# A vision tower layer on one core: negated attention scores, and GpSimd's weight subtractions in four pieces

## The chip, the cores and the metric

The kernel runs on one core of a Trainium2 chip. A core has five engines that work at the same time: TensorE (matrix products, written PE in the profile, its weight loads PEld), VectorE (DVE), ScalarE (ACT), GpSimd (POOL) and SyncE (SP, which here only starts transfers). The metric is the time of one execution on the device in microseconds, the median of several runs.

## What is computed

Eight images go through an edge filter, attention inside heads and a layer of eight experts. In short:

```python
h = edge(x)                                   # (8, 256, 256): two 3x3 filters, |.|, halved sum
xh = layernorm(h).reshape(8, 16, 16, 256)     # 16 heads of 16 rows in each image
q, k, v = xh @ Wq.T + bq, xh @ Wk.T + bk, xh @ Wv.T + bv
h = h + (softmax(q @ k.T) @ v).reshape(8, 256, 256)
n = layernorm(h)
p, e = top_k(softmax(n @ Wg.T), 2);  p = p / (p.sum(-1) + 1e-9)
for i in range(8):                            # a row counts only for its two experts
    a, b = split(n @ W1[i].T + b1[i], 2)
    h = h + weight_of(i) * ((a * sigmoid(b)) @ Wo.T + bo)
```

## The kernel before

The work runs in three stages, and each engine has its own program, written out by hand, with semaphores between the engines. The order inside an engine is the order of its code.

**Image stage** (to about 180 us). One image is a step. Eleven steps overlap four phases of neighbouring images: step s filters image s, projects and scores image s - 1, finishes attention of s - 2 and routes s - 3. VectorE's step contains, in this order near its end: the masked scores (L986, two instructions, one for each half of 128 rows, which add the mask to the scores in PSUM and also give each row's maximum `smax`), a wait for them, the negation of two columns L989 (`nsmax`, which releases ScalarE's exponentials L533), the normalisation L801 of the new image (two instructions from SBUF to SBUF, with mean and deviation per row; its result is what TensorE transposes first in the next step, L1204), `add_bias` L888 (two instructions with two inputs in SBUF, from step 3 on; the residual of image s - 3 is then stored) and the addition of the bias of v (L1002). In the last step with a new image L801 stands ahead of L986. ScalarE moves q and k out of PSUM with their biases (L524, four instructions an image).

**W1 and its halves.** The products with the experts' weights W1 are made with each operand split into a high and a low part. W1 comes in 16 chunks of 128 x 1024, two for each expert. The high part is a copy (on ScalarE, or on GpSimd at L673 for the last five chunks), the low part is GpSimd's subtraction of the high part from the loaded chunk (L620 in `split_low`). Eight chunks are made one per step of the image stage, right after GpSimd has made the reciprocal deviations of the new image (L629, L632) that L801 waits for. The other eight follow in a row behind the image stage; there each chunk's load (L648) waits for an earlier chunk's subtraction.

**Expert stage** (about 180 to 299 us). Rows are sorted by expert into 39 tiles of 128. For each tile TensorE transposes (L1273) and multiplies (L1288, 12 products); VectorE splits the transposed rows (L1062), adds the biases (L1070, L1072) and multiplies by ScalarE's sigmoid (L1077, both inputs in SBUF). Two buffers are used in turn: TensorE's next tile but one waits for L1062 and for the reads L1070 and L1072, and these stand behind L1077 in VectorE's queue.

**Combination** (to the end). GpSimd gathers each row's two results (L704), and the last product with Wo follows.

Of the kernel before, what the change touches and what calls it, by code (L numbers as in the profile page):

```python
# [21 lines left out]
F32 = mybir.dt.float32  # L22
# [4 lines left out]
ALU = mybir.AluOpType  # L27
ACT = mybir.ActivationFunctionType
AX = mybir.AxisListType

P = 128
IMAGES, CHANNELS, SIZE = 8, 3, 256
D = 256
KD = D // P
TILES_IN_IMAGE = SIZE // P
TILES = IMAGES * TILES_IN_IMAGE
HEAD = SIZE // 16
EXPERTS, TOP = 8, 2
H = 512
# [7 lines left out]
NEVER = -3.0e38  # L47


C_ID, C_MASK, C_IOTA, C_BASE, C_SEL, C_TILE = 0, 128, 256, 264, 272, 274  # L50
# [5 lines left out]
def shape_constants():  # L56
    import numpy as np
    c = np.zeros((P, C_ALL), np.float32)
    r = np.arange(P)
    c[:, C_ID:C_ID + P] = np.eye(P)  # L60
    c[:, C_UP:C_UP + P] = r[:, None] == r[None, :] - 1
    c[:, C_DOWN:C_DOWN + P] = r[:, None] == r[None, :] + 1
    c[:, C_MASK:C_MASK + P] = np.where(r[:, None] // HEAD == r[None, :] // HEAD, 0.0, NEVER)
    c[:, C_BEFORE:C_BEFORE + P] = r[:, None] < r[None, :]
    c[:, C_IOTA:C_IOTA + EXPERTS] = np.arange(EXPERTS)
    c[:, C_BASE:C_BASE + EXPERTS] = np.arange(EXPERTS) * REGION
    c[:9, C_SEL] = [1, 1, 1, 0, 0, 0, 1, 1, 1]
    c[:9, C_SEL + 1] = [0, 0, 0, 1, 1, 1, 0, 0, 0]
    c[:, C_TILE:C_TILE + MAX_TILES] = np.arange(MAX_TILES)
    return c  # L70
# [8 lines left out]
def _build(nc, ctx, x, scharr, wqT, wkT, wvT, bq, bk, bv, wgT, w1T, b1, woT, bo, consts, zeros, out):  # L79
    ds = bass.ds  # L80

    def sb(name, shape, dt=F32):
        return ctx.enter_context(nc.sbuf_tensor(name, shape, dt))
# [10 lines left out]
    def sem(name):  # L94
# [15 lines left out]
    w1_hi, res_in, top1 = overlaid(("w1_hi", EXPERTS * WE, F32R), ("res_in", TILES * D, F32), ("top1", TILES * H, F32))  # L110
    w1_lo, top2, result_all, weighed_all = overlaid(
        ("w1_lo", EXPERTS * WE, F32R), ("top2", TILES * H, F32), ("result", NB * D, F32), ("weighed", NB * H, F32))
# [34 lines left out]
    masked = work[:, 5120:5376].rearrange("p (t w) -> p t w", t=2)  # L147
# [22 lines left out]
    bv_all = sb("bv_all", [P, D])  # L170
    bo_all = sb("bo_all", [P, D])
    bqk = sb("bqk", [P, 2 * KD])
    wg_sb = sb("wg_sb", [P, KD, EXPERTS])
    taps = sb("taps", [P, 18])
    htap = sb("htap", [9, 4, 6])
# [3 lines left out]
    vare = sb("vare", [P, 2, 2])  # L179
    rstd = sb("rstd", [P, 2, 2])  # L180
    neg_half = sb("neg_half", [P, 2])
    smax = sb("smax", [P, 2])
    nsmax = sb("nsmax", [P, 2])
    ssum = sb("ssum", [P, 2])
    srec = sb("srec", [P, 2])
# [52 lines left out]

    S = {n: sem(n) for n in (
        "consts_in taps_in halo_taps_in qkv_in small_in regions_zeroed pads_set bf_set "  # L240
        "before_made bands_made bands_split halo_made qkv_hi qkv_split band_hi "
        "gray_first gray_made gray_hi_made gray_split conv_done edge_made h_made "
        "mv1_made rstd1_made xn1_made xT_done xT_hi_made xT_split q_done k_done v_done q_made k_made v_made "
        "s_done masked_made probs_made pT_done pT_made pv_done srec_made h2_made mv2_made rstd2_made xn2_made "
# [18 lines left out]
    STEPS = IMAGES + 3  # L263
    CHUNKS = EXPERTS * KD
    BY_POOL = IMAGES + 3
    EARLY = IMAGES

    def live(u):
# [166 lines left out]
    def _(act):  # L435
# [48 lines left out]
        for s in range(STEPS):  # L484
            if live(s + 1):
                gray_first(s + 1)
            if live(s - 1):
                u = s - 1
# [5 lines left out]
            if live(s - 2):  # L494
                u = s - 2
# [19 lines left out]
                split_high(s, stage[:, s % NS, :], stage_in[s % NS], 16 * (s // NS + 1))  # L515
            if live(s - 1):
                u = s - 1
                act.wait_ge(S["small_in"], 80)
                for n, (done, made, ps, dst) in enumerate((("q_done", "q_made", ps_q, qT), ("k_done", "k_made", ps_k, kT))):
                    act.wait_ge(S[done], u + 1)  # L520
                    if u >= 1:
                        act.wait_ge(S["s_done"], u)
                    for m in range(KD):
                        act.activation(dst[:, m], ps[:, m * SIZE:(m + 1) * SIZE], ACT.Identity,  # L524
                                       bias=bqk[:, n * KD + m:n * KD + m + 1]).then_inc(S[made], 1)
            if live(s - 1):
                u = s - 1
                act.wait_ge(S["masked_made"], u + 1)
                if u >= 1:
                    act.wait_ge(S["pT_done"], u)  # L530
                    act.wait_ge(S["srec_made"], u)
                for t in range(2):
                    act.activation(probs[:, t], masked[:, t], ACT.Exp, bias=nsmax[:, t:t + 1],  # L533
                                   accum_out=ssum[:, t:t + 1]).then_inc(S["probs_made"], 1)
            if live(s - 2):
                u = s - 2
# [79 lines left out]
    def _(pool):  # L616
        def split_low(c, staged):
            pool.wait_ge(S["w1_hi_made"], c + 1)
            cols = slice(c * 2 * H, (c + 1) * 2 * H)
            pool.tensor_tensor(w1_lo[:, cols], staged, w1_hi[:, cols].bitcast(F32), ALU.subtract)\  # L620
                .then_inc(S["w1_lo_made"], 1)

        steps = 0

# [85 lines left out]
    def _(dve):  # L710
# [11 lines left out]
        def step(ins):  # L722

            mark(ins)
            settle()
# [178 lines left out]
        for s in range(STEPS):  # L904
# [75 lines left out]
            if live(s - 1):  # L980
                u = s - 1
                dve.wait_ge(S["s_done"], u + 1)
                if u >= 1:
                    dve.wait_ge(S["probs_made"], 2 * u)
                for t in range(2):
                    last = dve.tensor_tensor_reduce(masked[:, t], ps_s[:, t * P:(t + 1) * P], cst[:, C_MASK:C_MASK + P],  # L986
                                                    1.0, NEVER, ALU.add, ALU.max, smax[:, t:t + 1])
                step(last)
                dve.tensor_scalar(nsmax[:, :], smax[:, :], -1.0, None, ALU.mult).then_inc(S["masked_made"], 1)  # L989
            if new and live(s + 1):  # L990
                if s >= 1:
                    dve.wait_ge(S["xT_done"], s)
# [370 lines left out]
```

## Time and profile before

| | |
|---|---|
| median of 3 runs | 356.65 us (355.91 to 357.85) |
| profiled execution, from its first to its last instruction | 353.9 us |
| TensorE busy | 287.5 us (81%) |
| VectorE busy | 263.7 us (75%) |
| GpSimd busy | 136.4 us (39%) |
| ScalarE busy | 122.9 us (35%) |

The profile comes from one execution. Busy time contains the time for which an instruction has begun and is held; so the length of one instruction, beside others of its kind, tells whether it was held. A chain of waits follows the work that ended last back to the start and says who was waited for.

### The profile page before, as it was taken

The numbers are of one execution on the slowest core, as the hardware profiler recorded it, in microseconds if no ns is written. First come the engines' busy times: TensorE is split into PE (matmuls) and PEld (weight loads), VectorE is DVE, ScalarE is ACT, GpSimd is POOL, SyncE is SP. The second block draws the span as 40 slices with busy tenths as digits, with TensorE's granted clock in tenths as the row PEclk, the third lists the DMA queues.
The fourth block names the chain that finished last, engine by engine and source line by source line (L and its number), as shares of the span: only waits on it lengthen the run. The fifth ranks groups of instructions, "written<-read, shape, count | busy, mean of one in ns | idle before, by whom it ended". The sixth has DMA issues, their size and how long they took to land.

```text
span 353.9 us, 6983 instructions
## 1 busy us (share of the span) xinstructions
PE 287.5 (81%) x1667; PEld 245.3 (69%) x1668; DVE 263.7 (75%) x713; ACT 122.9 (35%) x257; POOL 136.4 (39%) x149
## 2 busy tenths in 40 slices
PE   0378999999899894943059789999999999768896
PEld 0267988979789893932047557788888888568775
DVE  4914567898999967568928998787878788866764
ACT  1421454534526432222032223223333334354542
POOL 0003304155555455464748967200000000677760
PEclk9995999999999998575559999999999999989999
DMA  7464064154642230569946746833353333588782
GB/s 215 125 208 139 16 193 135 64 169 169 203 135 92 63 120 30 161 231 296 346 130 178 208 172 201 299 112 135 130 194 130 136 131 121 169 279 258 244 263 94
DMA packets 34260, 59.24 MB, mean 167 GB/s; under 512 B 5071, under 2 KB 22239, under 8 KB 33887
## 3 DMA queue, kind: packets, MB, share of 16 engines
q1 hardware_dynamic: 26640, 39.18, 33.4%
q0 software_dynamic: 6016, 18.88, 17.6%
q10 hardware_dynamic: 1583, 0.94, 1.0%
q8 instruction: 9, 0.15, 0.2%
q14 instruction: 12, 0.10, 0.1%
HBM read 40.22 MB, written 22.41 MB: 177 GB/s over the span
## 4 chain that ended last, share of the span: by engine, by line
PE 50%; DVE 17%; issue 11%; DMA 9%; POOL 9%; ACT 1%; SPq 1%; DVEq 0%; ACTq 0%; POOLq 0%
PE bank L1288 29%; PE bank L1149 7%; POOL top L704 5%; PE bank L1161 2%; DMA rows_in<-work,place_i 2%; DVE stats L788 2%; DMA top<-rows_gated,gated_i 2%; PE bank L1273 2%; PE bank L1154 2%; POOL rows_in L642 2%; PE bank L1320 2%; POOL rstd L632 2%; DVE work L929 1%; DVE work L801 1%; PE bank L1204 1%
## 5 line engine op out<-in xcount | busy, mean ns | idle before, releaser
L1288 PE MATMUL bank<-w_hi,xT 128*128 x312 | 107.2, 408 | 4.8 <-DVE xT L1062 4.8
L1288 PEld LDWEIGHTS bank<-w_hi,xT 128*128 128x128 f32 x312 | 59.6, 191 | 18.7 <-issue 7.1
L1288 PE MATMUL bank<-w_lo,xT 128*128 x156 | 61.8, 396 | 0.0
L1149 PE MATMUL bank<-w_lo,front_w 128*128 128x256 f32 x288 | 47.9, 317 | 15.0 <-DVE w_lo L762 15.0
L564 ACT ACTIVATE work<-work 128x512 f32<-128x512 f32 x39 | 24.6, 632 | 84.7 <-DVE work L1070 84.7
L1149 PEld LDWEIGHTS bank<-w_lo,front_w 128*128 128x128 f32 x288 | 41.4, 215 | 17.3 <-issue 13.4
L642 POOL DMA_INDIRECT rows_in<-work,place_i x32 | 32.5, 1016 | 32.3 <-DVE place_i L901 25.0
L1077 DVE TENSOR_TENSOR work<-work 128x512 f32<-128x512 f32 x39 | 36.4, 934 | 3.9 <-ACT work L564 1.0
L1072 DVE TENSOR_TENSOR work<-bank,shared 128x512 f32<-128x512 f32 x39 | 26.9, 689 | 11.5 <-PE bank L1288 10.6
L704 POOL DMA_INDIRECT top<-rows_gated,gated_i x32 | 31.3, 978 | 9.6 <-issue 9.1
L1288 PEld LDWEIGHTS bank<-w_lo,xT 128*128 128x128 f32 x156 | 30.0, 192 | 5.2
L1070 DVE TENSOR_TENSOR work<-bank,shared 128x512 f32<-128x512 f32 x39 | 26.9, 689 | 8.7 <-issue 4.6
L697 POOL TENSOR_TENSOR vare<-neg_half 128x2 f32<-128x2 f32 x2 | 0.9, 427 | 78.4 <-DMA rows_gated<-work 78.4
L629 POOL TENSOR_SCALAR vare<-mv 128x2 f32<-128x2 f32 x16 | 3.5, 221 | 71.3 <-DVE mv L794 71.3
L1161 PE MATMUL bank<-xT,front_w 128*128 128x256 f32 x192 | 27.9, 307 | 0.0
L1273 PE MATMUL bank<-cst,work 128*128 128x128 f32 x78 | 15.3, 281 | 14.2 <-DMA work<-rows_in 13.7
L1161 PEld LDWEIGHTS bank<-xT,front_w 128*128 128x128 f32 x192 | 26.3, 209 | 0.4
L1273 PEld LDWEIGHTS bank<-cst,work 128*128 128x128 f32 x78 | 10.6, 143 | 20.3 <-issue 15.8
L1104 DVE SCALAR_TENSOR_TENSOR weighed<-top,weight 128x512 f32<-128x512 f32 (+1 forms) x16 | 12.0, 753 | 11.6 <-DMA top<-rows_gated,gated_i 8.7
L1062 DVE TENSOR_TENSOR xT<-bank,xT 128x256 fp32r<-128x256 f32 x39 | 16.2, 417 | 4.0 <-ACT xT L557 4.0
L620 POOL TENSOR_TENSOR w_lo<-shared,w_hi 128x1024 fp32r<-128x1024 f32 x8 | 18.9, 2368 | 0.0
L533 ACT ACTIVATE work<-work,nsmax 128x128 f32<-128x128 f32 x16 | 6.3, 394 | 33.8 <-DVE nsmax L989 33.8
(158 smaller groups left out, 516.2 us busy)
## 6 DMA issues: line engine op xcount, KB each, us to landing
rows_gated<-work SPq DMA_DIRECT2D x39, 256.0 KB, 2.0
shared<-x SPq DMA_DIRECT2D x8, 768.0 KB, 6.4
work<-rows_in SPq DMA_DIRECT2D x38, 128.0 KB, 2.0
shared<-w1T SPq DMA_DIRECT2D x8, 512.0 KB, 3.8
shared<-b SPq DMA_DIRECT2D x8, 512.0 KB, 6.1
resid<-work SPq DMA_DIRECT2D x8, 256.0 KB, 2.4
work<-w1T POOLq DMA_DIRECT2D x4, 512.0 KB, 4.4
late<-w1T POOLq DMA_DIRECT2D x4, 512.0 KB, 4.5
```

Source lines behind the costliest of these rows:

```text
L564: act.activation(e_sig[:, p], e_b[:, p], ACT.Sigmoid).then_inc(S["e_sig_made"], 1)
L620: pool.tensor_tensor(w1_lo[:, cols], staged, w1_hi[:, cols].bitcast(F32), ALU.subtract)\
L642: pool.indirect_dma_start(rows_in, bass.IndirectOffsetOnAxis(ap=place_i[:, 2 * u + t, k:k + 1], axis=0), xn2[:, u % 2, t, :], None).then_i ...
L704: pool.indirect_dma_start(rows[:, t * H:(t + 1) * H], None, rows_gated[0:MAX_TILES * P, :], bass.IndirectOffsetOnAxis(ap=gated_i[:, t, k:k ...
L1062: dve.tensor_tensor(xT_e[:, p, 1], ps_et[p][:, 0:KD * P].rearrange("p (k n) -> p k n", k=KD), xT_e[:, p, 0].bitcast(F32), ALU.subtract).th ...
L1070: dve.tensor_tensor(e_b[:, p], ps_b[p][:, :], b1_all[:, ds(off + H, H)], ALU.add).then_inc(S["e_b_made"], 1)
L1072: dve.tensor_tensor(e_a[:, p], ps_a[p][:, :], b1_all[:, ds(off, H)], ALU.add).then_inc(S["e_a_read"], 1)
L1077: dve.tensor_tensor(e_out[:, p], e_a[:, p], e_sig[:, p], ALU.mult).then_inc(S["e_out_made"], 1)
L1149: pe.matmul(dst, band[:, g, 3 * k + dx, :], (gray_hi, gray_lo)[f][:, t, dx:dx + SIZE], start=(n == 0), stop=False)
L1161: last = pe.matmul(ps[:, m * SIZE:(m + 1) * SIZE], wqkv[w][:, g, k, m * P:(m + 1) * P], xT_f[:, f, k, :], start=(n == 0), stop=(n == 3 * K ...
L1273: last = pe.transpose(ps_et[p][:, k * P:(k + 1) * P], e_in[:, p, k * P:(k + 1) * P], ident)
L1288: last = pe.matmul(ps[:, :], xT_e[:, p, g, k, :], (w1_hi, w1_lo)[f][:, ds(off + k * 2 * H + col, H)], start=(n == 0), stop=(n == 3 * KD - 1))
```

## The change

The scores are formed with the opposite sign: ScalarE evacuates q with scale -1 and a bias -bq that it makes once (`neg_bq`, at image 0, with a wait for it). The mask is positive, VectorE takes the minimum of the masked negated scores, which is the negated maximum of the scores, and this is the bias of the exponential as it stands; the exponential reads its input with scale -1. The negation L989 and the wait between it and L986 are removed, and the masked scores now release ScalarE. GpSimd's subtraction of a chunk is issued as four instructions of 128 x 256 in place of one of 128 x 1024; the last one signals.

```diff
-    c[:, C_MASK:C_MASK + P] = np.where(r[:, None] // HEAD == r[None, :] // HEAD, 0.0, NEVER)
+    c[:, C_MASK:C_MASK + P] = np.where(r[:, None] // HEAD == r[None, :] // HEAD, 0.0, -NEVER)
...
+    PIECES = 4
...
-                act.wait_ge(S["small_in"], 80)
+                if u == 0:
+                    act.wait_ge(S["small_in"], 80)
+                    act.activation(neg_bq[:, :], bqk[:, 0:KD], ACT.Copy, scale=-1.0).then_inc(S["neg_bq_made"], 1)
+                    act.wait_ge(S["neg_bq_made"], 1)
...
+                        bias = neg_bq[:, m:m + 1] if n == 0 else bqk[:, KD + m:KD + m + 1]
                         act.activation(dst[:, m], ps[:, m * SIZE:(m + 1) * SIZE], ACT.Identity,
-                                       bias=bqk[:, n * KD + m:n * KD + m + 1]).then_inc(S[made], 1)
+                                       bias=bias, scale=(-1.0, 1.0)[n]).then_inc(S[made], 1)
...
-                    act.activation(probs[:, t], masked[:, t], ACT.Exp, bias=nsmax[:, t:t + 1],
+                    act.activation(probs[:, t], masked[:, t], ACT.Exp, bias=nsmax[:, t:t + 1], scale=-1.0,
                                    accum_out=ssum[:, t:t + 1]).then_inc(S["probs_made"], 1)
...
             pool.wait_ge(S["w1_hi_made"], c + 1)
-            cols = slice(c * 2 * H, (c + 1) * 2 * H)
-            pool.tensor_tensor(w1_lo[:, cols], staged, w1_hi[:, cols].bitcast(F32), ALU.subtract)\
-                .then_inc(S["w1_lo_made"], 1)
+            for n in range(PIECES):
+                part = slice(n * 2 * H // PIECES, (n + 1) * 2 * H // PIECES)
+                cols = slice(c * 2 * H + part.start, c * 2 * H + part.stop)
+                last = pool.tensor_tensor(w1_lo[:, cols], staged[:, part], w1_hi[:, cols].bitcast(F32), ALU.subtract)
+            last.then_inc(S["w1_lo_made"], 1)
...
-                                                    1.0, NEVER, ALU.add, ALU.max, smax[:, t:t + 1])
-                step(last)
-                dve.tensor_scalar(nsmax[:, :], smax[:, :], -1.0, None, ALU.mult).then_inc(S["masked_made"], 1)
+                                                    1.0, -NEVER, ALU.add, ALU.min, nsmax[:, t:t + 1])
+                last.then_inc(S["masked_made"], 1)
```

## Rows read from the trace of the kernel before

**Rows 1.** The page, part 4: shares of the chain that ended last, by engine.

```profile
PE 50%; DVE 17%; issue 11%; DMA 9%; POOL 9%; ACT 1%; SPq 1%; DVEq 0%; ACTq 0%; POOLq 0%
```

**Rows 2.** One step: stretch, length, busy of five engines (instructions), clock, DMA share, GB/s.

```profile
91.04:106.42 15.38, 14.44 (x108) 13.22 (x109) 14.23 (x56) 7.08 (x18) 8.29 (x9) 1.00 0.51 164
```

**Rows 3.** Timeline of its end: start us, us, engine, line, operation [idle before].

```profile
102.65 0.72 POOL L632 TENSOR_TENSOR rstd<-vare,neg_half 128x2 f32<-128x2 f32 x1
...
102.98 0.16 DVE L876 TENSOR_TENSOR earlier<-earlier,hit 128x8 bf16<-128x8 bf16 x1
...
103.32 2.38 POOL L620 TENSOR_TENSOR w_lo<-shared,w_hi 128x1024 fp32r<-128x1024 f32 x1
...
103.67 2.06 DVE L989 TENSOR_SCALAR nsmax<-smax 128x2 f32<-128x2 f32 x1
...
105.64 0.72 DVE L801 TENSOR_SCALAR shared<-work,mv,rstd 128x256 f32<-128x256 f32 x2
...
106.29 0.87 DVE L888 SCALAR_TENSOR_TENSOR work<-bo_all,wsum,work 128x256 f32<-128x256 f32 x2
...
106.42 0.66 PE L1204 MATMUL bank<-cst,shared 128*128 128x128 f32 x4 [0.94 <-DVE shared L801]
```

**Rows 4.** Groups by line (busy us, mean ns); L989: ns min/median/max, first and last start.

```profile
L620 POOL TENSOR_TENSOR w_lo<-shared,w_hi 128x1024 fp32r<-128x1024 f32 x8 | 18.9, 2368 | 0.0
...
L688 POOL TENSOR_TENSOR rstd<-neg_half 128x2 f32<-128x2 f32 x1 | 0.2, 193 | 4.2 <-PE bank L1288 4.2
...
L989 DVE TENSOR_SCALAR nsmax<-smax x8: 169/1180/2115, 43.9 to 151.8; 128x2 f32<-128x2 f32 x8
```

**Rows 5.** Timeline of the last normalisation, and the group of all first transposes.

```profile
134.07 2.35 POOL L620 TENSOR_TENSOR w_lo<-shared,w_hi 128x1024 fp32r<-128x1024 f32 x1
134.22 2.67 DVE L801 TENSOR_SCALAR shared<-work,mv,rstd 128x256 f32<-128x256 f32 x2 [0.26 <-POOL rstd L632]
...
136.95 0.44 PE L1204 MATMUL bank<-cst,shared 128*128 128x128 f32 x2 [3.67 <-DVE shared L801]
...
L1204 PE MATMUL bank<-cst,shared 128*128 128x128 f32 x32 | 5.7, 305 | 8.0 <-DVE shared L801 8.0
```

**Rows 6.** Timeline of the expert stage, VectorE and GpSimd.

```profile
198.18 1.05 POOL L673 CAST w_hi<-late 128x1024 fp32r<-128x1024 f32 x1
199.31 2.39 POOL L620 TENSOR_TENSOR w_lo<-late,w_hi 128x1024 fp32r<-128x1024 f32 x1
...
199.56 2.70 DVE L1077 TENSOR_TENSOR work<-work 128x512 f32<-128x512 f32 x1 [0.16 <-DVE work L1072]
...
212.48 0.69 DVE L1077 TENSOR_TENSOR work<-work 128x512 f32<-128x512 f32 x1 [0.34 <-ACT work L564]
```

**Rows 7.** The chain in order of time (start us, us): three tiles' products, eight and one apart.

```profile
187.36 2.74 PE bank L1288 x12
...
217.71 2.75 PE bank L1288 x12
...
220.68 2.75 PE bank L1288 x12
```

**Rows 8.** Timeline of image 0: second evacuation of q and k, scores.

```profile
41.06 0.84 ACT L524 ACTIVATE work<-bank,bqk 128x256 f32<-128x256 f32 x2 [0.28 <-PE bank L1161]
...
42.30 1.06 PE L1249 MATMUL bank<-work 128*128 128x128 f32 x8
```

**Rows 9.** Timeline: the projections of q and k in a regular step and behind the pause.

```profile
96.52 3.22 PE L1161 MATMUL bank<-xT,front_w 128*128 128x256 f32 x24
...
143.15 5.47 PE L1161 MATMUL bank<-xT,front_w 128*128 128x256 f32 x24
```

**Rows 10.** Timeline behind the image stage: a scatter's trigger, a small tensor_scalar, the next subtraction.

```profile
172.14 0.96 POOL L642 DMA_INDIRECT rows_in<-work,place_i  x1 [0.30 <-issue]
...
172.60 2.92 DVE L1036 TENSOR_SCALAR work<-work 1x39 f32<-1x39 f32 x1
173.13 2.35 POOL L620 TENSOR_TENSOR w_lo<-work,w_hi 128x1024 fp32r<-128x1024 f32 x1
```

More of the change, by code:

```diff
@@ L172, in _build @@
     bqk = sb("bqk", [P, 2 * KD])
+    neg_bq = sb("neg_bq", [P, KD])
     wg_sb = sb("wg_sb", [P, KD, EXPERTS])
@@ L181, in _build @@
     neg_half = sb("neg_half", [P, 2])
-    smax = sb("smax", [P, 2])
     nsmax = sb("nsmax", [P, 2])
@@ L240, in _build @@
         "consts_in taps_in halo_taps_in qkv_in small_in regions_zeroed pads_set bf_set "
-        "before_made bands_made bands_split halo_made qkv_hi qkv_split band_hi "
+        "neg_bq_made before_made bands_made bands_split halo_made qkv_hi qkv_split band_hi "
         "gray_first gray_made gray_hi_made gray_split conv_done edge_made h_made "
```

## Prediction, made before the changed kernel was run

> **What bounds the kernel now.** I read the page's chain first: TensorE holds half of it and VectorE 17% [rows 1]. That is a mean over unlike stages, so the next view is the timeline, stage by stage. In the image stage (one image per step, regular steps of 15.38 us) TensorE is busy for 14.44 us of a step at full clock [rows 2]; the rest is one pause of 0.94 us, ahead of the transposes L1204, which wait for the normalised rows of L801 [rows 3]. The timeline of such a step shows why L801 is late. GpSimd starts its W1 subtraction L620 at 103.32 and ends at 105.70. VectorE comes to the two-column negation L989 at 103.67 and ends it at 105.73, 0.03 us behind the subtraction: 2.06 us where the fastest of these instructions takes 0.17 [rows 3, 4]. A tensor_scalar whose operands all lie in SBUF thus stands still while GpSimd streams. L989 isn't special: at 134.22 L801 itself, which there comes ahead of L989, is the victim, 2.67 us for the pair, and TensorE pauses for 3.67 us [rows 5]. In the expert stage the same happens to the product L1077 (two SBUF inputs): 2.70 us beside L620, 0.69 later on, when GpSimd has no chunk left [rows 6].
>
> **The change, part by part.**
>
> *The negation L989 and the wait ahead of it go.* This alone gives little. L801 then arrives at about 103.67 and is held as L989 was. Its pair would end 0.47 us behind the subtraction, as at 134 (134.07 + 2.35 = 136.42, pair done at 136.89) [rows 5], instead of 0.66 (105.70 to 106.36) [rows 3]: 0.19 us a step.
>
> *The subtraction in four pieces* decides the sum. A piece lasts between 2.37 / 4 = 0.59 us (nothing fixed) and 2.18 / 4 + 0.19 = 0.74 (the two-column subtraction-sized L688 taken as all fixed) [rows 4]; I take 0.65. No row of before shows a GpSimd instruction followed by its like while VectorE waits, so whether VectorE gets in between is the open question. My forecast is that it does. Then, in the step of rows 3, piece 1 ends at 103.97. If L801's two instructions go through together they are done at 103.97 + 0.47 = 104.44; if a piece slips in between, at 105.09. Before it was 106.36. Both are over 0.94 us earlier, so TensorE becomes the bound of the step and no more than its pause is won. The pauses ahead of L1204 sum to 8.0 us; without the 3.67 of the last, 4.33 are left, over five steps [rows 5]. The lower bound comes from L888, next on VectorE and also with two SBUF inputs: if each of its two instructions waits for a piece as well, it ends at 105.09 + 2 x 0.65 + 0.87 less about 0.13 for each instruction that has started before its port is free (L1077: 0.56 us behind the subtraction's end, 0.69 alone [rows 6]), so at 107.0, against 107.16. Then VectorE is hardly ahead for the next step and a step wins some 0.2 us, five of them 1.0. I take 3.0, nearer to the upper end, as a part of the pieces will be over by then.
>
> At 134 no convolution covers the pause. The pair would end at 134.07 + 0.65 + 0.47 = 135.19 or, with a piece between, 135.84, against 136.89: 1.05 to 1.70, taken as 1.3. There and at the last image L989 is not held, and the exponentials wait for it; its 0.17 us goes [rows 4], from the chain once: 0.2 with its wait.
>
> In the expert stage eight tiles take 217.71 - 187.36 = 30.35 us, while the next takes 2.97 [rows 7]; 30.35 - 8 x 2.97 = 6.6 us are lost, beside the last six subtractions. L1077 now waits up to 2.70 - 0.69 = 2.0 us; in pieces at most 0.65, or 1.05 behind the copy L673, which stays whole [rows 6]. What is left of the loss is between nothing and about 0.3 us for each of some ten tiles (GpSimd's stage gets longer): the gain is 3.6 to 6.6, taken as 4.8. All later work follows TensorE, so this gain stays.
>
> *What GpSimd pays.* Per chunk 0 to 3 x 0.19 us for the extra pieces, and the VectorE work let in. Beside the image stage this is hidden: GpSimd is busy for 8.29 of 15.38 us [rows 2]. In the expert stage the late chunks belong to experts 4 to 7, whose tiles (39 for eight experts) come after the first sixteen or so; if that cover failed, each chunk would hold TensorE by what it is late.
>
> *What ScalarE gets.* One negation of two columns at image 0 and a wait for it; behind it in ScalarE's queue stand the evacuations L524 of q and k, and TensorE's score products wait for these. Its price lies between nothing and one evacuation, 0.42. The evacuations end at 41.06 + 0.84 = 41.90 and the scores start at 42.30 [rows 8], so the 0.40 between hides it; uncovered it would cost up to 0.42 once. The sign in 16 evacuations of q and in 16 exponentials adds no instruction, and minimum for maximum none; nothing taken.
>
> *The clock.* Behind the 3.67 us pause the 24 projections L1161 take 5.47 us, in a regular step 3.22 [rows 9]: TensorE is at the lower clock of 1.2 GHz. A pause of about 2.4 us might keep the clock at 2.4: 0 to 2.25 us of gain, nothing taken, since over 2 us of pause are left.
>
> The Trainium skill, page "SBUF — State Buffer", section "Who interferes with whom", says that such a pair of engines shares one port pair, which the first to come holds for a whole instruction while the other fully blocks. L989 agrees (0.03 us behind the subtraction's end [rows 3]). "Whole instruction" the trace doesn't bear out for a short GpSimd one: L876, with two SBUF inputs, runs in 0.16 us in the midst of L632 [rows 3]. By that rule a wait ends with a piece, which is the forecast.
>
> **The sum.** 3.0 + 1.3 + 0.2 + 4.8 = 9.3 us. The profiled execution's span is 353.9, so 344.6 after; the median of the runs is 2.75 us above that span (launch and end, which nothing here touches), so 356.65 - 9.3 = 347.3. With the ends (1.0 + 1.05 + 0 + 3.6 = 5.7, and 4.33 + 1.7 + 0.2 + 6.6 + 2.25 = 15.1) the forecast's own range is 341.6 to 351.
>
> **Rivals.**
>
> *GpSimd keeps the port through all four pieces (slower).* For it: a GpSimd instruction starts before the one ahead of it has ended (L620 at 103.32, L632 until 103.37 [rows 3]), so the port may never be seen free. And the small tensor_scalar L1036 waits from 172.60 past the end of a DMA trigger at 173.10; the subtraction then starts at 173.13 and L1036 ends at 175.52, 0.04 behind it [rows 10]: a waiting VectorE was passed over at a boundary. Against it: L876 above, and that a DMA trigger is no streaming read. The Trainium skill, page "GPSIMD Engine Reference", section "2.1 Instruction dispatch", speaks for this rival: consecutive Pool instructions are no barrier, a core goes on to the next one as soon as its share is done. Its price: with o us for each extra piece, five steps change by 3o - 0.19, the step at 134 by 3o, six tiles by 3o: 36o - 0.95. From o = 0.03 on it is slower; at the 0.19 of L688 it is 5.9 us, at 0.12 it is 3.4: 360.0 us.
>
> *Only the expert stage gains.* VectorE gets in, but L888 waits for pieces three and four, the residual's store and the next edge sum behind it come no earlier, and the image stage wins nothing. L1077 alone between pieces speaks for a gain there in any case: about 3.6 + 1.05 = 4.6, so 352.0.
>
> *The change doesn't do what it says.* The pieces cost nothing but give nothing (o = 0): L801 takes L989's place, 0.95 us, 355.7.
>
> **How the numbers follow.** Forecast 0.58 (347.3), only the expert stage 0.12 (352.0), GpSimd keeps the port 0.22 (360.0), no effect 0.08 (355.7). About 0.5% (1.8 us) is what a measurement of this kernel can tell from no change. Faster by more: 0.58 + 0.10 = 0.68. Slower by more: 0.21, nearly all of the second-last case. Within: 0.11. The range from 341.6 to 360.0 takes in the forecast, the two mild cases and half of the slower one.
>
> **What would show it.** If right: L801 of a regular step starts right behind L986 and its pair lasts 0.9 to 1.6 us; the pause ahead of L1204 is gone and steps are 14.5 to 15.1 us; L1077 lasts 0.7 to 1.7 us between 187 and 218, and tiles there come every 3.0 to 3.3 us. If VectorE is passed over, L801's pair lasts 2.6 us or more and ends just behind the fourth piece, and L1077 still takes over 2.3. If pieces show 0.8 us or more each, I have mis-sized them. The prediction fails in another way if TensorE isn't the bound of a step once L801 is early, for instance because the edge sums, held by the residual's store, come late.

## The result and the profile after

The changed kernel takes 347.06 us (median of 4 runs, 345.31 to 348.11), the kernel before, measured beside it, 357.25 us (355.91 to 358.02): ratio 0.9715 with an interval of 0.9679 to 0.9752. The prediction was 347.3 us. The profiled execution has a span of 345.9 us against 353.9.

The page of the changed kernel, its head, its busy times and the shares of its chain by engine, which answer to [rows 1]:

```profile
span 345.9 us, 7024 instructions
...
PE 288.2 (83%) x1667; PEld 247.4 (72%) x1668; DVE 251.6 (73%) x705; ACT 124.0 (36%) x258; POOL 149.3 (43%) x197
...
PE 49%; DVE 15%; DMA 14%; POOL 10%; issue 7%; SPq 2%; ACT 1%; DVEq 0%; POOLq 0%; ACTq 0%
```

VectorE is busy for 12.1 us less (263.7 to 251.6), though it has only eight instructions fewer: time in which it was held is gone. GpSimd pays 12.9 us more (136.4 to 149.3). On the chain DMA rises from 9% to 14%. The scatter `rows_in<-work,place_i` is part of that (2.3% to 3.8% of the span): this transfer has become something to wait for in the image stage. Most of the rest lies behind that stage, and e1, which cuts nothing, has 13% too.

One step of the image stage, in the columns of [rows 2], and its end in order of time, as in [rows 3] (L627 is the subtraction, L808 the normalisation, L895 `add_bias`, L1210 the first transposes, L908 the place numbers, that is where each row goes among the rows sorted by expert, L649 the triggers of the scatter, the transfer that writes the rows there):

```profile
89.63:104.45 14.82, 14.53 (x109) 13.24 (x108) 13.59 (x55) 7.29 (x18) 9.37 (x13) 1.00 0.52 172
```

```profile
102.76 0.75 POOL L627 TENSOR_TENSOR w_lo<-shared,w_hi 128x256 fp32r<-128x256 f32 x1
...
102.98 0.68 DVE L808 TENSOR_SCALAR shared<-work,mv,rstd 128x256 f32<-128x256 f32 x1
...
103.45 1.53 POOL L627 TENSOR_TENSOR w_lo<-shared,w_hi 128x256 fp32r<-128x256 f32 x2
103.58 0.82 DVE L808 TENSOR_SCALAR shared<-work,mv,rstd 128x256 f32<-128x256 f32 x1
...
104.32 1.82 DVE L895 SCALAR_TENSOR_TENSOR work<-bo_all,wsum,work 128x256 f32<-128x256 f32 x2
...
104.45 0.66 PE L1210 MATMUL bank<-cst,shared 128*128 128x128 f32 x4 [0.30 <-DVE shared L808]
...
107.31 0.17 DVE L908 CAST place_i<-place_f 128x4 int32<-128x4 f32 x1
...
107.77 1.06 POOL L649 DMA_INDIRECT rows_in<-work,place_i  x1 [1.91 <-DVE place_i L908]
```

VectorE does get in between two pieces, one instruction at a time. The first piece runs from 102.76 to 103.51. The first L808 begins at 102.98, is held, and ends at 103.66; unhindered it takes some 0.4 us. The second piece starts at 103.45, ahead of the second L808, which again waits for a piece. So it goes on in turns: piece, L808, piece, L808, piece, L895, piece, L895. TensorE's pause falls from 0.94 us to 0.30.

The forms of the instructions that were cut or held (ns: least, median, most) and the group of all first transposes, for [rows 4, 5]:

```profile
L627 POOL TENSOR_TENSOR w_lo<-shared,w_hi x32: 713/774/916, 30.0 to 134.3; 128x256 fp32r<-128x256 f32 x32
...
L1083 DVE TENSOR_TENSOR work<-work x39: 691/693/1609, 184.8 to 300.0; 128x512 f32<-128x512 f32 x39
```

```profile
L1210 PE MATMUL bank<-cst,shared 128*128 128x128 f32 x32 | 6.2, 324 | 3.6 <-DVE shared L808 3.6
```

The pauses ahead of the transposes fall from 8.0 us to 3.6, of which 3.01 stand at the last image, whose timeline is:

```profile
132.10 3.06 POOL L627 TENSOR_TENSOR w_lo<-shared,w_hi 128x256 fp32r<-128x256 f32 x4
132.25 1.46 DVE L808 TENSOR_SCALAR shared<-work,mv,rstd 128x256 f32<-128x256 f32 x2 [0.26 <-POOL rstd L639]
...
133.77 1.11 PE L1210 MATMUL bank<-cst,shared 128*128 128x128 f32 x4 [3.01 <-DVE shared L808]
```

In the expert stage the longest product (L1083, two inputs in SBUF) falls from 2.70 us to 1.61. The chain there, for [rows 7], and the longest wait, for [rows 6] (L680 is the copy of the high part):

```profile
184.35 2.77 PE bank L1294 x12
...
209.03 2.77 PE bank L1294 x12
212.02 2.78 PE bank L1294 x12
```

```profile
190.67 0.57 POOL L655 DMA_DIRECT2D late<-w1T  x1 [0.30 <-POOL w_lo L627]
191.23 1.06 POOL L680 CAST w_hi<-work 128x1024 fp32r<-128x1024 f32 x1
191.23 1.61 DVE L1083 TENSOR_TENSOR work<-work 128x512 f32<-128x512 f32 x1 [0.32 <-ACT work L569]
```

Eight tiles take 209.03 - 184.35 = 24.68 us where they took 30.35, and 8 x 2.97 would be 23.8. What is left stands mostly behind the copy, which was not cut.

**Where the time went.** I cut every profile at the same events: the first transposes of the first and of the eighth image, the products with W1 of the first and of the 36th tile (from the timeline of TensorE and the chain; the last three of the 39 tiles take another 8.8 us in every kernel and stand in the column to the end). The table has all kernels of this study (us):

| kernel | until first transposes | first to eighth transposes | to first expert product | first to 36th tile | to the end | span |
|---|---|---|---|---|---|---|
| before | 32.94 | 104.01 | 45.27 | 113.61 | 58.07 | 353.9 |
| after | 34.33 | 99.44 | 44.71 | 109.01 | 58.41 | 345.9 |
| e1 negated only | 32.70 | 103.09 | 43.47 | 113.92 | 58.6 | 351.8 |
| e2 pieces only | 34.51 | 100.30 | 44.65 | 107.87 | 59.1 | 346.4 |
| e3 late pieces | 34.92 | 103.24 | 43.83 | 109.16 | 59.1 | 350.2 |
| e4 early pieces | 33.01 | 99.43 | 43.28 | 114.13 | 57.8 | 347.6 |
| e5 two pieces | 34.62 | 101.92 | 43.80 | 109.58 | 58.4 | 348.3 |
| e6 eight pieces | 32.93 | 97.54 | 43.89 | 107.90 | 58.7 | 341.0 |
| e7 subtract later | 32.45 | 98.50 | 45.45 | 109.22 | 58.8 | 344.4 |
| e8 and copies | 32.88 | 98.62 | 44.82 | 107.88 | 57.9 | 342.1 |
| e9 sixteen pieces | 34.31 | 101.10 | 44.32 | 109.00 | 59.3 | 348.0 |
| e10 eight, negation kept | 32.89 | 97.46 | 44.82 | 108.53 | 58.8 | 342.5 |
| e11 later, eight | 33.65 | 101.44 | 45.15 | 108.27 | 60.1 | 348.6 |
| e12 places first | 32.59 | 98.43 | 43.14 | 108.79 | 59.5 | 342.4 |

Against before, after wins 4.57 us in the image steps, 0.56 behind them and 4.60 in the tiles, and gives back 1.39 at the start and 0.34 at the end: 8.00 us of span. The 1.39 is not the change's: the first column goes from 32.45 to 34.92 with no order by edit; kernels with whole early subtractions have 32.70 (e1) and 34.92 (e3), with cut ones 33.01 (e4) and 34.33 (after). The columns in the middle, not the totals, tell what an edit does, and not equally well: the image steps agree within 0.15 us between kernels with the same early subtractions (after and e4, e1 and e3), the tiles of kernels with the same late ones differ by up to 1.35 (e2 and e7), and the column behind the steps goes from 43.14 to 45.45 with no order by edit.

### The profile page after: what moved, and what is told of

Same layout as the page of the kernel before. It is cut to its first block, busy times and chain, and to the rows that moved or that the text cites. A ratio compares the mean times of both kernels' runs of the same rounds, so it can differ in the third digit from the quotient of the medians.

```text
span 345.9 us, 7024 instructions
## 1 busy us (share of the span) xinstructions
PE 288.2 (83%) x1667; PEld 247.4 (72%) x1668; DVE 251.6 (73%) x705; ACT 124.0 (36%) x258; POOL 149.3 (43%) x197
## 4 chain that ended last, share of the span: by engine, by line
PE 49%; DVE 15%; DMA 14%; POOL 10%; issue 7%; SPq 2%; ACT 1%; DVEq 0%; POOLq 0%; ACTq 0%
PE bank L1294 28%; PE bank L1155 6%; POOL rows_in L649 5%; POOL top L711 5%; DMA top<-rows_gated,gated_i 4%; DMA rows_in<-work,place_i 4%; PE bank L1167 3%; PE bank L1279 3%; DMA work<-rows_in 2%; DVE work L895 2%; PE bank L1326 2%; PE bank L1160 2%; DVE work L808 1%; DVE shared L808 1%; PE bank L1244 1%
## 5 line engine op out<-in xcount | busy, mean ns | idle before, releaser
L1155 PE MATMUL bank<-w_lo,front_w 128*128 128x256 f32 x288 | 48.9, 322 | 14.9 <-DVE w_lo L769 14.9
L1155 PEld LDWEIGHTS bank<-w_lo,front_w 128*128 128x128 f32 x288 | 42.2, 219 | 17.4 <-issue 13.5
L649 POOL DMA_INDIRECT rows_in<-work,place_i x32 | 33.7, 1052 | 25.5 <-DVE place_i L908 18.2
L1083 DVE TENSOR_TENSOR work<-work 128x512 f32<-128x512 f32 x39 | 29.7, 762 | 3.6 <-DVE work L1078 0.3
L1167 PE MATMUL bank<-xT,front_w 128*128 128x256 f32 x192 | 27.1, 300 | 0.0
L1167 PEld LDWEIGHTS bank<-xT,front_w 128*128 128x128 f32 x192 | 25.5, 203 | 0.4
L627 POOL TENSOR_TENSOR w_lo<-shared,w_hi 128x256 fp32r<-128x256 f32 x32 | 24.0, 781 | 0.0
L461 ACT ACTIVATE shared<-bank 128x512 f32<-128x512 f32 x16 | 9.6, 601 | 23.1 <-PE bank L1160 23.1
```

What stands on the lines that cost most here:

```text
L627: last = pool.tensor_tensor(w1_lo[:, cols], staged[:, part], w1_hi[:, cols].bitcast(F32), ALU.subtract)
L649: pool.indirect_dma_start(rows_in, bass.IndirectOffsetOnAxis(ap=place_i[:, 2 * u + t, k:k + 1], axis=0), xn2[:, u % 2, t, :], None).then_i ...
L1083: dve.tensor_tensor(e_out[:, p], e_a[:, p], e_sig[:, p], ALU.mult).then_inc(S["e_out_made"], 1)
L1155: pe.matmul(dst, band[:, g, 3 * k + dx, :], (gray_hi, gray_lo)[f][:, t, dx:dx + SIZE], start=(n == 0), stop=False)
L1167: last = pe.matmul(ps[:, m * SIZE:(m + 1) * SIZE], wqkv[w][:, g, k, m * P:(m + 1) * P], xT_f[:, f, k, :], start=(n == 0), stop=(n == 3 * K ...
```

## The experiments

**Which part does it.** Four kernels take the change apart. e1 keeps the negated scores and cuts nothing:

```diff
-    PIECES = 4
+    PIECES = 1
```

> The negated scores alone, the subtractions whole. If a held VectorE instruction is let in only when a whole GpSimd instruction has ended, the normalisation takes the place of the removed negation: its pair lasts 2.5 to 2.7 us and ends 0.47 us behind the subtraction, 0.19 us earlier in a step than before, about 1 us in all: ratio to the kernel before 0.995 to 1.00. The expert stage is as before (eight tiles in 30.3 us). If the removed operation itself carries the gain of the image stage, that stage gains 4 us here too and the ratio is 0.985 to 0.99.

Measured: ratio 0.995 [0.9925, 0.9976]. The image steps win 104.01 - 103.09 = 0.92 us, the tiles nothing. The normalisation L808 takes the negation's place behind the whole subtraction, where its pair would otherwise take 0.72:

```profile
102.54 2.39 POOL L627 TENSOR_TENSOR w_lo<-shared,w_hi 128x1024 fp32r<-128x1024 f32 x1
...
102.77 2.63 DVE L808 TENSOR_SCALAR shared<-work,mv,rstd 128x256 f32<-128x256 f32 x2
```

e2 is the kernel before with only the subtraction cut into four, the negation of two columns kept:

```diff
-            pool.tensor_tensor(w1_lo[:, cols], staged, w1_hi[:, cols].bitcast(F32), ALU.subtract)\
-                .then_inc(S["w1_lo_made"], 1)
+            for n in range(PIECES):
...
+            last.then_inc(S["w1_lo_made"], 1)
```

> The pieces alone, the negation and its wait stay. If each VectorE instruction that meets the port waits for one piece, the negation takes piece 1 (0.6 to 0.8 us in place of 2.06), the two normalisations pieces 2 and 3, and the first residual addition piece 4; the normalised rows come 0.3 to 0.6 us earlier than in the kernel before and some 0.75 us later than in the changed one, so the image stage gains 1 to 3 us of its 4.5. The expert stage gains its whole 5.7 us. Ratio 0.975 to 0.983. If the negation is what matters, no gain in the image stage: 0.984 to 0.987.

Measured: 0.9724 [0.9678, 0.9771], better than expected and not to be told from the whole change. Its image steps win 3.71 us, where 1 to 3 were expected. Its timeline has the negation (L992) at 0.42 us in place of the 2.06 of [rows 3]; the normalised rows are done 2.32 us behind the subtraction's start (105.78 against 103.46), in after 1.64:

```profile
103.46 2.91 POOL L623 TENSOR_TENSOR w_lo<-shared,w_hi 128x256 fp32r<-128x256 f32 x4
103.81 0.42 DVE L992 TENSOR_SCALAR nsmax<-smax 128x2 f32<-128x2 f32 x1
104.14 1.64 DVE L804 TENSOR_SCALAR shared<-work,mv,rstd 128x256 f32<-128x256 f32 x2
...
105.84 0.33 PE L1207 MATMUL bank<-cst,shared 128*128 128x128 f32 x1 [0.61 <-DVE shared L804]
```

In the image steps the negation's removal is worth 100.30 - 99.44 = 0.86 us beside the pieces, about the 0.92 that it is worth alone. It isn't the same gain: alone it is 0.18 to 0.24 in each of the four regular steps from the third on, beside the pieces 0.68 in one step (14.37 against 15.05) and about 0.2 in others, and the last step gives 0.54 back. It doesn't show in the totals because e2's tiles took 1.14 us less than those of after. That is within what tiles with four late pieces spread over (107.87 to 109.22 in the table); that it comes from where copies and products happen to meet is argued, not shown.

e3 and e4 cut only the eight late chunks, or only the eight early ones:

```diff
-    PIECES = 4
+    EARLY_PIECES, LATE_PIECES = 1, 4
...
+            PIECES = EARLY_PIECES if c < EARLY else LATE_PIECES
```

> Negated scores; only the eight chunks behind the image stage are subtracted in pieces. Expected: the expert stage as in the changed kernel (eight tiles in about 24.7 us, 5.7 us gained), the image stage as with the negated scores alone (1 us): ratio 0.980 to 0.984. If the stages' gains don't add up (a later start of the gathers, a load that is hidden anyway), the ratio lies nearer to 1.

> Negated scores; only the eight chunks of the image stage are subtracted in pieces. Expected: steps of 14.85 us and the normalisation's pair at 1.4 us as in the changed kernel, the product of the expert stage held for up to 2.0 us as before (eight tiles in 30 us): 4.5 to 5 us gained, ratio 0.985 to 0.988. The rival, that the pieces matter only in the expert stage, gives 0.995 or more.

Measured: 0.9841 [0.9804, 0.9879] and 0.9885 [0.9833, 0.9936]; e4 has 4 and 1 in place of 1 and 4. Both lie a hair above the expected range, which their intervals cover. The table shows the two parts apart: e3 has the image steps of e1 (103.24) and the tiles of after (109.16, 4.76 less than e1), e4 the image steps of after (99.43, 3.66 less than e1) and the tiles of before (114.13).

**How short a piece.** The whole change with two, eight and sixteen pieces (`PIECES = 2`, `8`, `16`).

> The changed kernel with two pieces of 512 columns. A piece should last about 1.3 us. If every held VectorE instruction waits for the end of the piece in progress and a next piece then goes ahead of the next one, the normalisation's pair waits for both pieces and lasts about 2.5 us, nearly as long as before, and the residual additions are free; the image stage then gains 1 to 2 us only. In the expert stage the product waits for at most 1.3 us: 3 to 5 us gained. Ratio 0.981 to 0.988, above the changed kernel's 0.972.

> The changed kernel with eight pieces of 128 columns. With some 0.14 us more for each extra piece (four unhindered pieces take 2.80 us, one 2.38) a piece lasts 0.42 us and a chunk 3.4. The normalisation's pair then waits twice for up to 0.42 us and lasts 0.9 to 1.0 us in place of 1.41, the residual additions 1.3 to 1.4 in place of 1.82: 0.8 to 0.9 us earlier for the gather's row numbers in each step. If the step still hangs on these, it falls from 14.85 to 14.5 us, 1 to 2 us less in all, ratio 0.967 to 0.972; if the extra instructions cost more than they give, 0.973 or more.

> The whole change with sixteen pieces of 128 x 64 for a chunk. An unhindered subtraction takes 2.38 us in one instruction, 2.80 in four, 3.45 in eight, so about 4.6 in sixteen. Theory (VectorE waits for the piece in progress, each further instruction costs GpSimd some 0.15 us, and TensorE bounds the steps from eight pieces on): steps stay at 14.37 us, the expert stage is as with eight, ratio 0.960 to 0.967. Rival 1 (shorter waits go on paying): 0.955 or less. Rival 2 (GpSimd's late chunks now come too late and TensorE waits for them): 0.970 or more, and a pause of TensorE ahead of a product with the low parts.

Measured: 0.9816 [0.9785, 0.9846] with two, 0.9639 [0.9598, 0.9681] with eight, 0.9802 [0.976, 0.9844] with sixteen. Two came out as expected, eight better than expected. From one piece to eight the image steps fall without a break (103.09, 101.92, 99.44, 97.54). With eight, TensorE never pauses in a regular step; the windows of two of them:

```profile
88.32:102.69 14.37, 14.37 (x109) 13.22 (x108) 13.00 (x55) 7.21 (x18) 9.78 (x17) 1.00 0.55 176
102.69:117.07 14.38, 14.38 (x110) 13.23 (x109) 12.66 (x55) 6.81 (x17) 9.43 (x16) 1.00 0.25 85
```

With sixteen they rise to 101.10, and the theory as put down for e9 is wrong. Its rival 2, that late chunks come too late, isn't what happened either: the tiles take 109.00, as with four. The loss is in the image stage, in GpSimd's own queue. The timelines of GpSimd and VectorE with sixteen pieces, and with eight:

```profile
104.47 5.89 POOL L627 TENSOR_TENSOR w_lo<-shared,w_hi 128x64 fp32r<-128x64 f32 x16
...
107.81 0.28 DVE L908 CAST place_i<-place_f 128x4 int32<-128x4 f32 x1
...
110.53 1.06 POOL L649 DMA_INDIRECT rows_in<-work,place_i  x1 [0.17 <-issue]
```

```profile
100.59 3.87 POOL L627 TENSOR_TENSOR w_lo<-shared,w_hi 128x128 fp32r<-128x128 f32 x8
...
104.35 0.17 DVE L908 CAST place_i<-place_f 128x4 int32<-128x4 f32 x1
...
104.81 1.06 POOL L649 DMA_INDIRECT rows_in<-work,place_i  x1 [0.34 <-DVE place_i L908]
```

The scatter's triggers stand behind the subtraction on GpSimd. With eight pieces the subtraction is done at 104.46, 0.06 us ahead of the place numbers; with sixteen at 110.36, when the place numbers had been there since 108.09. The steps become 15.49 us.

**What sets the step of 14.84 us with four pieces.** The chain of the changed kernel, in order of time, no longer goes through the residual's store, on which the chain of before waits in the step of [rows 3]:

```profile
107.18 3.53 DMA resid<-work
```

In the chain of after the scatter stands there:

```profile
104.40 1.75 DVE work L895 x2
106.14 0.60 DVE work L1008
...
107.77 1.06 POOL rows_in L649
...
112.16 2.40 DMA rows_in<-work,place_i
...
114.59 0.74 DVE work L808 x2
```

`add_bias`, held twice, delays the bias of v (L1008) and the place numbers; these release the scatter, and the second normalisation writes the rows that an earlier scatter reads, so it waits until that has landed: 0.75 to 0.96 us in four steps of after (at 84.88, 99.74, 114.59 and 129.08), in none of these steps before. If this sets the step, the place numbers must go first. e12:

```diff
-            if gated and s < STEPS - 1:
-                add_bias(s - 3)
...
             if gated and new:
                 topk_places(s - 3)
+            if gated and s < STEPS - 1:
+                add_bias(s - 3)
```

> The whole change with four pieces, and on VectorE the residual's two instructions stand behind the place numbers instead of ahead of the bias of v. Theory (the image step of 14.85 us is set by the scatter: held residual, bias of v, place numbers, four scatter triggers, their landing, the second normalisation, which writes the rows that the scatter reads): the place numbers come 0.9 to 1.7 us earlier, the steps fall to 14.4 us, 97 us from the first to the eighth transposes against 99.44, ratio 0.963 to 0.967. Rival (the residual's store, which the edge sums of the next image wait for, is as late as the scatter): steps stay at 14.8 us or get longer, ratio 0.970 or more.

Measured: 0.9647 [0.9603, 0.9691]. Place numbers are ready 3.40 us behind the subtraction's start (104.35 against 100.95) where they took 4.72 (107.48 against 102.76). Regular steps are 14.39, 14.69 and 14.45 us where after has 14.38, 14.82 and 14.84. That is part of what was expected: 98.43 us for the image steps, not 97. In the longer step the scatter is waited for again (it lands 3.86 us after the start of its last trigger, in after 2.40; why it takes longer here isn't shown), and the timeline shows the rival's wait beside it, ahead of the edge sums L817:

```profile
92.95 0.76 DVE L817 TENSOR_TENSOR work<-shared 128x256 f32<-128x256 f32 x2 [0.52 <-DMA resid<-work]
...
97.93 0.41 DVE L808 TENSOR_SCALAR work<-work,mv,rstd 128x256 f32<-128x256 f32 x1 [0.52 <-DMA rows_in<-work,place_i]
```

Both theories thus hold in part: the scatter set the step, and once it goes first, the residual's store, now later, is as late as the scatter.

**Out of the way altogether.** e7 cuts only late chunks (in four) and lets GpSimd begin an early subtraction when the normalised rows and the residual are made; e8 also cuts the late copies into four; e11 is e7 with eight pieces for all chunks.

```diff
             if s < EARLY:
+                pool.wait_ge(S["xn1_made"], s + 1)
+                if s >= 3:
+                    pool.wait_ge(S["res_made"], 2 * (s - 2))
                 split_low(s, stage[:, s % NS, :])
```

> Negated scores, late chunks in pieces; in the image stage the subtraction stays whole but waits until VectorE has written the normalised rows and added the residual's bias. If it is only the port that holds VectorE there, its pair of normalisations lasts 0.72 us and its additions 0.87, as alone, the pause of TensorE ahead of the transposes goes, and steps are TensorE's own 14.5 us: 2 us less than the changed kernel, 0.964 to 0.970. What speaks against it: the subtraction now ends about 1.5 us later and pushes the scatter's triggers, or meets VectorE's grey sums behind; then nothing is won and the ratio is 0.972 to 0.978.

> The same, and GpSimd's five copies of late chunks also in four pieces. In the changed kernel two products of the expert stage still last 1.44 and 1.61 us, behind such a copy; if the copy holds the port like the subtraction, they fall below 1.0 and the 0.9 us that eight tiles lose there goes, for 0.3 to 0.6 us more on GpSimd for each copy. 0 to 0.9 us less than the run with later subtractions alone.

> The whole change with eight pieces, and in the image stage GpSimd begins a chunk's subtraction only when the new image is normalised and the residual is made. Theory (TensorE bounds the steps with eight pieces already, so the later start has nothing left to win there; only the last step's pause can change): 97.0 to 98.0 us from the first to the eighth transposes, ratio 0.960 to 0.967, the same as eight pieces alone. Rival (held instructions still cost in the image stage): 96.5 us or less, 0.958 or less. Rival (the later subtraction holds the place numbers instead): steps of 14.6 us or more, 0.968 or more.

Measured: 0.9662 [0.9615, 0.9709], 0.9723 [0.9689, 0.9757] and 0.9846 [0.9802, 0.989]. e7 came out in its expected range, though not by its theory: the image steps are 0.94 us shorter than in after, not 2, and the sixth is still 14.85 us. Its timeline shows who is held once the normalisation (here L812) and `add_bias` are out of reach: the two-input place numbers (L909), 1.85 us where 0.19 is usual, and behind them the scatter.

```profile
102.65 2.39 POOL L628 TENSOR_TENSOR w_lo<-shared,w_hi 128x1024 fp32r<-128x1024 f32 x1 [1.84 <-DVE shared L812]
...
103.23 1.85 DVE L909 TENSOR_TENSOR placed<-chosen_all,place 128x32 f32<-128x32 bf16 x1
...
105.80 1.06 POOL L650 DMA_INDIRECT rows_in<-work,place_i  x1 [0.76 <-DVE place_i L912]
```

e8 is inconclusive: its profiled tiles are 1.34 us shorter than e7's, its median isn't lower. Its products did not fall below 1.0 us as expected: the longest lasts 1.41 (at 190.90), begun beside the first piece of a copy and let in only when the third had ended (191.76). e11 missed in the direction of its second rival, by another way: the place numbers are held little, but the longer subtraction, begun later, ends later than they do (109.65, place numbers 106.55) and the scatter stands behind it, as GpSimd's timeline shows:

```profile
105.19 4.46 POOL L628 TENSOR_TENSOR w_lo<-shared,w_hi 128x128 fp32r<-128x128 f32 x8 [1.83 <-DVE shared L812]
109.82 1.06 POOL L650 DMA_INDIRECT rows_in<-work,place_i  x1 [0.17 <-issue]
```

**Is the negation still worth anything?** e10 is e2 with eight pieces.

> The kernel before with only the subtraction cut, into eight pieces; the scores stay positive and the negation of two columns stays. With four pieces the negation costs the image stage 0.86 us (100.30 against 99.44 us from the first to the eighth transposes). Theory (with eight pieces the normalised rows lie some 0.5 us ahead of TensorE, and the negation with its wait of about 0.3 us fits in there): steps of 14.4 us, 97.6 to 98.1 us from the first to the eighth transposes, where the whole change with eight pieces has 97.54; ratio 0.962 to 0.968. Rival (the negation is on the path as before): 98.4 us or more, steps of 14.5 or more.

Measured: 0.9695 [0.9662, 0.9728], a little outside the expected range, but the image steps decide, and they are as the theory has them: 14.37 us each, 97.46 in all, where the negated scores have 97.54. The negation (L992) waits little (ns: 169, 174, 487 for least, median, most), and TensorE no longer waits for the rows behind it:

```profile
L992 DVE TENSOR_SCALAR nsmax<-smax x8: 169/174/487, 43.8 to 145.1; 128x2 f32<-128x2 f32 x8
```

With eight pieces the first half of the change brings nothing in the image steps. Whether it brings anything elsewhere isn't shown: the intervals of e6 and e10 overlap.

**The fastest** are eight pieces (0.9639 [0.9598, 0.9681]) and places first with four (0.9647 [0.9603, 0.9691]); the intervals touch that of the change (0.9679 to 0.9752) at most by 0.0012.

## Why the prediction came out as it did

**VectorE gets in at the end of a piece: right.** The prediction's second case, a piece between the two L808, is what happens: they end 1.64 us behind the subtraction's start, where the prediction's numbers gave 105.09 - 103.32 = 1.77. The rule that I cited, from the Trainium skill, page "SBUF — State Buffer", section "Who interferes with whom", has a wait end with the instruction that holds the ports, and the order of pieces and L808 above agrees. The first rival (GpSimd keeps the ports through all four) is wrong for the pieces of four that the forecast is about; that it isn't wrong everywhere is shown at the end. Its first piece of evidence, that a piece is recorded as starting 0.06 us before its forerunner ends, is still seen (103.45 against 103.51), and VectorE gets in there all the same.

**The negation's removal alone, 0.95 us: right.** 0.92 in e1, 0.18 to 0.24 in each of four steps where 0.19 was forecast. "Only the expert stage gains" and "no effect" are refuted by 99.44 against 104.01.

**Five steps, 3.0 us: too small, inside its bounds, and by another path than forecast.** The steps from the second to the sixth win 0.78, 0.95, 1.00, 0.56 and 0.54, together 3.83. The first three win the whole pause, the other two only part of it: the prediction's lower bound was worked out from `add_bias` waiting for pieces three and four, and it does wait, but what that delays is not the residual's store, as the prediction's rival and its last sign had it, but the place numbers and the scatter.

**The step at 134, 1.3 us (1.05 to 1.70): wrong, 0.67.** The term itself was sized rightly: L808 is done 133.71 - 132.10 = 1.61 us behind the subtraction's start, where it took 136.89 - 134.07 = 2.82, a gain of 1.21. What the step leaves out is that the start of the subtraction comes later by the wait for the scatter: 12.81 us behind the seventh transposes (132.10 - 119.29) where it was 12.27 (134.07 - 121.80). 1.21 - 0.54 = 0.67. e12 shows the cause: with the scatter earlier the distance is back at 12.26 (129.35 - 117.09) and the step is 13.93 us, 1.22 less than the 15.15 of before.

**The expert stage, 4.8 us: right.** 4.60 from the first to the 36th tile, 4.76 by e3 against e1. Eight tiles alone win 5.67; 0.73 of it goes back in the first tile (184.35 - 178.48 = 5.87 us against 187.36 - 182.22 = 5.14), where the products themselves take 5.48 us against 4.93, TensorE being at the lower of its two clocks for longer (mean granted clock 0.50 against 0.58). What is left of the waits stands behind the copy, as the prediction had it: the longest product, 1.61, stays under its 0.69 + 1.05.

**A piece, 0.65 us: too small.** 0.71 to 0.92, median 0.77, in the image stage; up to 1.21, median 0.74, behind it. Four without VectorE beside them take 2.80 us (at 43.16), 0.70 each, inside the bounds of 0.59 to 0.74; being held in turn by VectorE comes on top.

**GpSimd's price "hidden, 8.29 of 15.38 us busy": right for four pieces and for the wrong reason.** An idle share is no cover. The cover is the 1.91 us for which GpSimd waits for the place numbers ahead of the scatter, and e9 and e11 use it up.

**ScalarE nothing: nothing seen.** The scores of image 0 start 43.62 - (42.38 + 0.84) = 0.40 us behind the last evacuation, as in [rows 8].

**The clock, nothing taken: nothing that follows the pause, so the reason was wrong.** I had the pause's length decide. The projections behind the pause take 5.32 us of the chain before (pause 3.67), 4.49 in after (3.01), but 4.25 in e1 (3.67), and 5.32 again in e2 (2.47) and e6 (1.93); the mean granted clock in them is 0.50, 0.63, 0.67, 0.50 and 0.50. A shorter pause doesn't bring the full clock back sooner in these runs.

The sum, 9.3 us, was put together from terms some of which were off in both directions (3.83 for 3.0, 0.67 for 1.3, 4.60 for 4.8, 0.56 behind the steps for 0.2, in a column that moves by more than that anyway). That the median fell within 0.3 us of 347.3 is partly luck. The sum gave a span of 344.6 us, and the profiled one is 345.9: 8.0 us less, not 9.3. The 2.75 us that the prediction added for launch and end were misread: every run on record lies 1.8 to 1.9 us above its own span, and the other 0.9 is that the execution profiled of before was faster than its median (353.9 + 1.85, about 355.8, against 356.65). That of after was 0.70 slower than its median (347.76 against 347.06); the 1.39 us at its start would be more than enough for that, which isn't shown. So the medians fell by 9.6 us where the profiles fell by 8.0.

## What to carry to other kernels

Where a longer GpSimd instruction streams from SBUF as here, VectorE's instructions with two SBUF inputs, or a tensor_scalar from SBUF to SBUF, waited for one whole instruction of GpSimd in these runs, so the length of the longer engine's instructions is the thing to tune: cut them until the wait fits into the slack ahead of the consumer, and no further, since each cut costs GpSimd some 0.15 us and delays whatever stands behind in its queue. Take as GpSimd's cover the time to the next thing that its own queue owes to others, not its idle share. Look in the trace whether the waiting engine really gets in between the pieces: in some places here it did not (last section). Compare stages between fixed events, since a total moves by more than 1 us for reasons of the start alone.

## What the runs showed of the hardware that was not expected

Beside the subtractions in four pieces GpSimd and VectorE take turns in the image steps, one instruction each, even where VectorE has several in a row (102.76 to 106.14 above). Behind a trigger of a transfer that need not be so. In the run with sixteen pieces a product starts during a trigger (L655), and the copy behind the trigger goes first:

```profile
197.45 0.57 POOL L655 DMA_DIRECT2D late<-w1T  x1 [0.30 <-POOL w_lo L627]
197.59 2.03 DVE L1083 TENSOR_TENSOR work<-work 128x512 f32<-128x512 f32 x1
198.01 1.06 POOL L680 CAST w_hi<-work 128x1024 fp32r<-128x1024 f32 x1
```

The product ends at 199.62, 0.55 us behind the copy; it had been waiting since 197.59, 0.42 before the copy began. This is the case of [rows 10] (a small tensor_scalar passed over behind a scatter's trigger), and in it the first rival describes what happens. The same page of the Trainium skill says that the order of issue decides who blocks; behind a trigger these two runs differ from that, and the measurement decides.

A trigger alone doesn't settle it, and neither does a boundary between pieces. The tensor_scalar of [rows 10], begun beside the same trigger, is let in at once in after, with four pieces, and is held past seven of eight pieces in e10 (its L1039; e6 and e11 have the same):

```profile
169.03 0.65 DVE L1042 TENSOR_SCALAR work<-work 1x39 f32<-1x39 f32 x1
169.55 2.77 POOL L627 TENSOR_TENSOR w_lo<-work,w_hi 128x256 fp32r<-128x256 f32 x4
```

```profile
165.91 3.48 DVE L1039 TENSOR_SCALAR work<-work 1x39 f32<-1x39 f32 x1
166.44 3.33 POOL L623 TENSOR_TENSOR w_lo<-work,w_hi 128x128 fp32r<-128x128 f32 x8
```

With two pieces (e5) it is held past both, for 3.06 us; every kernel with four late pieces has about 0.65. In e8 a product is passed over at two boundaries of a cut copy (190.90 to 192.31). What decides who goes first there stays open.

The cost of one more instruction on GpSimd: unhindered subtractions take 2.38, 2.80, 3.48 and 4.61 us (near 43 us, image 1) in one, four, eight and sixteen, so 0.14 to 0.16 for each more. A cast of 128 x 1024 takes 1.05 us whole and 1.90 in four (at 190.67 in e8), 0.28 for each more, with VectorE beside it; the last one of e8 (at 208.12), with no product beside it, takes 1.42, 0.12 for each more.

The time until the first transposes differs by up to 2.5 us between kernels (32.45 to 34.92), whatever the edit. In after the third nine products of the filters take 2.29 us (at 23.20), in before 1.33 (at 22.95). That looks like the lower clock, but the granted clock on record is 1.00 in both stretches. Why they differ stays open.
